# Contiguous one-hot tables, later transposes, and a rearranged start and seam in a scan-plus-experts kernel

**Trace summary.** The page is one execution under the profiler, slowest core; times in us unless marked ns, Lnnn a source line. Parts: engine busy times, 40 slices in busy tenths (PEclk is TensorE's granted clock), DMA queues, the critical chain, the costliest instruction groups (busy, mean ns, idle before and its releaser), DMA issues.

```text
span 1428.7 us, 23191 instructions
## 1 busy us (share of the span) xinstructions
PE 1200.1 (84%) x7363; PEld 729.2 (51%) x7363; DVE 1076.9 (75%) x1742; ACT 742.4 (52%) x1213; POOL 700.1 (49%) x431
## 2 busy tenths in 40 slices
PE   5777777777776776599999999999998898898985
PEld 1212222222221232277774478777776777677763
DVE  3789998999999999767871147667767776777773
ACT  5644734474457353352221036666666676666662
POOL 0656664566466856302441046555554544444442
PEclk8789898989798999879997699999999999999998
DMA  3500410142014200333462048888898998889873
GB/s 112 234 17 0 176 75 31 59 169 82 31 45 163 101 30 0 129 127 60 74 182 30 0 75 252 252 258 249 243 264 252 280 268 268 260 272 277 264 248 45
DMA packets 56568, 212.61 MB, mean 149 GB/s; under 512 B 7728, under 2 KB 7856, under 8 KB 45504
## 3 DMA queue, kind: packets, MB, share of 16 engines
q1 hardware_dynamic: 33920, 160.53, 32.8%
q0 software_dynamic: 22304, 49.82, 16.8%
q10 hardware_dynamic: 288, 1.57, 0.3%
HBM read 173.62 MB, written 38.27 MB: 148 GB/s over the span
## 4 chain that ended last, share of the span: by engine, by line
PE 43%; DVE 22%; issue 13%; DMA 12%; ACT 5%; POOL 2%; DVEq 2%; POOLq 0%; ACTq 0%; SPq 0%
PE pu L1054 21%; DVE dA L1198 11%; PE py L1067 8%; DMA out<-yb,dest 7%; PE yp L992 5%; DVE hc L1207 4%; DMA xg<-rows_dram,source 4%; PE pr L1106 3%; DVE u L1153 2%; PE tp L1076 2%; POOL out L659 2%; DVE stat L1135 1%; PE pp L912 1%; DVE yb L1300 1%; ACT dA L773 1%
## 5 line engine op out<-in xcount | busy, mean ns | idle before, releaser
L1054 PE MATMUL pu<-xT,up_hl 128*128 128x256 f16 (+3 forms) x4608 | 460.9, 263 | 1.4 <-ACT xT L859 1.3
L992 PE MATMUL yp<-hc,ident 128*128 128x512 f32 x512 | 315.4, 718 | 151.3 <-DVE hc L1207 151.0
L1054 PEld LDWEIGHTS pu<-xT,up_hl 128*128 128x128 f16 (+1 forms) x4608 | 422.0, 108 | 32.7 <-issue 2.6
L659 POOL DMA_INDIRECT out<-yb,dest x111 | 225.2, 2029 | 419.6 <-DVE yb L1300 348.9
L577 POOL TENSOR_TENSOR dBu<-du,Bb 128x1024 f32<-128x1024 f32 x128 | 300.9, 2352 | 188.4 <-DVE dA L1198 188.1
L1198 DVE TENSOR_TENSOR_SCAN dA<-dA,dBu 128x512 f32<-128x512 f32 x256 | 310.5, 1218 | 38.1 <-ACT dA L773 37.9
L992 PEld LDWEIGHTS yp<-hc,ident 128*128 128x128 f32 x512 | 88.1, 210 | 358.8 <-DVE hc L1207 345.5
L773 ACT ACTIVATE dA<-delta,negA 128x512 f32<-128x512 f32 x256 | 171.1, 686 | 143.0 <-DVE hc L1207 142.5
L1067 PE MATMUL py<-dn_hl,a_hl 128*128 128x512 f16 (+1 forms) x999 | 226.2, 379 | 0.0
L1269 DVE SCALAR_TENSOR_TENSOR up_hl<-up_raw,up_hl 128x704 f16<-128x704 f32 x200 | 177.5, 889 | 61.6 <-ACT up_hl L833 61.2
L1207 DVE TENSOR_TENSOR hc<-dA,Cb 128x512 f32<-128x512 f32 x256 | 170.9, 673 | 0.0
(11 more groups left out here) (175 smaller groups left out, 867.1 us busy)
## 6 DMA issues: line engine op xcount, KB each, us to landing
up_raw<-in_upT SPq DMA_DIRECT2D x50, 1408.0 KB, 6.3
dn_raw<-in_downA SPq DMA_DIRECT2D x50, 512.0 KB, 5.5
Bb<-bc_dram SPq DMA_DIRECT2D x16, 1024.0 KB, 4.7
Cb<-bc_dram SPq DMA_DIRECT2D x16, 1024.0 KB, 4.7
dn_raw<-in_downB SPq DMA_DIRECT2D x50, 192.0 KB, 6.4
out<-xs SPq DMA_DIRECT2D x16, 256.0 KB, 2.0
rows_dram<-row SPq DMA_DIRECT2D x16, 256.0 KB, 2.1
xg<-rows_dram SPq DMA_DIRECT2D x8, 512.0 KB, 4.5
```

What stands on the lines that cost most here:

```text
L659: pool.indirect_dma_start(out=out[:, :], out_offset=bass.IndirectOffsetOnAxis(ap=dest[:, b.s, t:t + 1], axis=0), in_=yb[:, b.s, t, :], in_ ...
L992: pe.matmul(yp[n % 2][:], ident[:], hc[:, r, :], start=False, stop=False, skip_group_check=True).then_inc(sum_done, 1)
L1054: mm = pe.matmul(pu[c][0:m, half * TB:half * TB + b.w], up_hl[:, b.s, w, k, half * I + at:half * I + at + m], xT[:, b.x, v * KT + k, 0:b.w ...
```

**Starting point.**

| | before |
|---|---|
| median time | 1431.91 us |
| profiled execution, its own time | 1430.46 us |
| its span in the trace | 1428.7 us |
| TensorE matmul busy | 1200.1 us (84%) |
| VectorE busy | 1076.9 us (75%) |
| ScalarE busy | 742.4 us (52%) |
| GpSimd busy | 700.1 us (49%) |
| chain that ended last: TensorE | 43% |
| chain: VectorE | 22% |
| chain: "issue" | 13% |
| chain: DMA | 12% |

**Task.**

```python
# first layer, on ctx (hidden states) and z = layernorm(x)
u = silu(conv(in_proj(ctx)) + conv_b)
dt_lo, Bm, Cm = split(x_proj(u))
delta = softplus(dt_proj(dt_lo) + dt_b)
state = state * exp(delta * A) + delta * u * Bm          # over 512 steps
y = (sum_n state * Cm + D * u) * silu(z)
x = x + y
# second layer, on h = layernorm(x), 2048 tokens
scores = softmax(h @ gate_w.T)                            # 16 experts
keep the best 2 of 4 groups, then the best 4 experts; normalise the weights
out = sum over experts e of cw[:, e] * swiglu(h @ up[e].T) @ down[e].T
out = out + swiglu(h @ shared_up.T) @ shared_down.T
x = x + out
```

**Modification.** The one-hot tables change from [.., column, k] to [k, .., column], so that the operands of each of the 64 matmuls are contiguous. In each block the transposes of the gathered rows come behind the next block's up products, and their copies behind its silu. The copy of the gather's indices moves from GpSimd to VectorE. The scan's delta, u and du share one tile, half of it free during the last batch; the shared expert's first weights and rows are loaded there, split after the scan, and its first up products run ahead of the last batch's normalised transposes and gating. At the start the moments and part of the silus come earlier, the weights are waited for in two groups, and a table with both exp and log is loaded by hand.

```diff
-        in_line = ...nc.sbuf_tensor("in_line", [P, P, KTN], BF16)
-        in_tile = ...nc.sbuf_tensor("in_tile", [P, NV, MAXT, KTN], BF16)
+        in_line = ...nc.sbuf_tensor("in_line", [P, KTN, P], BF16)
+        in_tile = ...nc.sbuf_tensor("in_tile", [P, KTN, NV, MAXT], BF16)
...
-                    values = in_tile[:].rearrange("p v a k -> p (v a) k")
+                    values = in_tile[:].rearrange("p k v a -> p k (v a)")
-                        mm = pe.matmul(pr[:, 0:NV * MAXT], in_line[:, :, k], values[:, :, k], ...
+                        mm = pe.matmul(pr[:, 0:NV * MAXT], in_line[:, k, :], values[:, k, :], ...
...
-                dve.tensor_tensor(in_tile[:, 1], in_tile[:, 0], cols3(t_kt[:], MAXT), ALU.mult)
+                dve.tensor_tensor(in_tile[:, :, 1], in_tile[:, :, 0], rows3(t_kt[:], MAXT), ALU.mult)
...
             def turn(cur, nxt, after):                       # TensorE
+                if nxt:
+                    up(nxt)
                 if after is not None and after.turned:
                     turn_xg(after)
-                if nxt:
-                    up(nxt)
                 down(cur)
...
-            for c in range(LC):                              # TensorE at the seam, before scan_over
-                turn_xn(NB - 1, c, 2)
-                ...gate...
             scan_over(pe)
             pe.wait_ge(route_const, 2)
             turn_xg(blk(0))
             up(blk(0))
+            for c in range(LC):
+                turn_xn(NB - 1, c, 2)
+                ...gate...
...
-            scan_over(sp)                                    # the loads at the seam
+            sp.wait_ge(dA_ready, DS * ET * (NB - 1))
+            sp.wait_ge(dbu_ready, 8 * ET * (NB - 1))
+            sp.wait_ge(sum_done, DS * ET * (NB - 1))
             load_up(blk(0), E)
+            load_dn(blk(0), E)
+            sp.wait_ge(row_stored[0], 16 * LC)
+            load_xg(blk(0))
+            scan_over(sp)
             store_x2(NB - 1)
             load_xg(blk(2))
             for c in range(LC):
                 store_row(LC * (NB - 1) + c, c % 2)
             load_up(blk(1), E + 1)
...
             scan_over(act)                                   # ScalarE at the seam
+            for k in range(KT):
+                hi_up(blk(0), k)
+            take_xT(blk(0))
+            hi_dn(blk(0))
             for c in range(LC):
-                hi_up(blk(0), c)
                 high(NB - 1, c, 2)
                 copy_xnT(NB - 1, c, 2)
...
             for c in range(LC):                              # VectorE at the seam
                 add_x(NB - 1, c, 2)
+                lo_up(blk(0), c)
             moments(NB - 1)
             for c in range(LC):
                 low(NB - 1, c, 2)
-                lo_up(blk(0), c)
...
-                pool.tensor_copy(source[...], tok_of[...]).then_inc(source_ok, 1)   # in gather
+                dve.tensor_copy(source[...], tok_of[...]).then_inc(source_ok, 1)    # in point
...
+            act.preload_act_table_set(EXP_LN)                # at the start, after silu_u and silu_z
```

More of the change, by code:

```diff
@@ L55 @@
 WS = 64.0
+EXP_LN = "natural_log_exp_and_others"
 IC = [(c * P, min(P, I - c * P)) for c in range(-(-I // P))]
@@ L138, in pb @@
             return scan_mem.enter_context(nc.psum_tensor(name, [P, 512], F32))
+        ring = sb("ring", [P, 2, 3, ET, L])
+        delta, u, du = [ring[:, :, i] for i in range(3)]
         Bb = sb("Bb", [P, DS, L])
@@ L147, in build @@
         hc = sb("hc", [P, 4, L])
-        delta = sb("delta", [P, 2, ET, L])
-        u = sb("u", [P, 2, ET, L])
-        du = sb("du", [P, 2, ET, L])
         xs = sb("xs", [P, 2, LC, H])
@@ L173, in sb @@
             return ctx.enter_context(nc.sbuf_tensor(name, shape, dt))
-        up_raw = sb("up_raw", [P, 2, KT, 2 * I])
-        dn_raw = sb("dn_raw", [P, 2, NC, H])
+        up_raw = [sb("up_raw0", [P, KT, 2 * I])]
+        dn_raw = [sb("dn_raw0", [P, NC, H])]
+        xg = [sb("xg0", [P, BT, RW], F16)]
+        up_raw.append(sb("up_raw1", [P, KT, 2 * I]))
+        dn_raw.append(sb("dn_raw1", [P, NC, H]))
+        xg.append(sb("xg1", [P, BT, RW], F16))
         up_hl = sb("up_hl", [P, 2, 2, KT, 2 * I], F16)
@@ L244, in build @@
         before = sb("before", [P, P])
-        xg = sb("xg", [P, 2, BT, RW], F16)
         inverse_mem = ExitStack()
         count_up = inverse_mem.enter_context(nc.sbuf_tensor("count_up", [P, P], BF16))
-        in_line = inverse_mem.enter_context(nc.sbuf_tensor("in_line", [P, P, KTN], BF16))
-        in_tile = inverse_mem.enter_context(nc.sbuf_tensor("in_tile", [P, NV, MAXT, KTN], BF16))
+        in_line = inverse_mem.enter_context(nc.sbuf_tensor("in_line", [P, KTN, P], BF16))
+        in_tile = inverse_mem.enter_context(nc.sbuf_tensor("in_tile", [P, KTN, NV, MAXT], BF16))
         inverse_mem.close()
@@ L264, in build @@
         w_in = sem("w_in")
+        cw_in = sem("cw_in")
         ctx_in = sem("ctx_in")
@@ L388, in part @@
         def part(buf, b, e):
-            return buf[:].rearrange("p b e l -> p (b e l)")[:, bass.ds(e * L + (b % 2) * (ET * L), L)]
+            return buf[:, b % 2].rearrange("p e l -> p (e l)")[:, bass.ds(e * L, L)]
         def prev_of(b):
@@ L427, in _ @@
             sp.dma_start(inp_w[:], in_projT).then_inc(inp_in, 16)
-            for dst, src in ((xp_w[:], x_projT), (dt_w[:], dt_projT), (taps[:], conv_w),
-                             (cbias[:], conv_b), (dtbias[:], dt_b), (alog[:], A_log), (Dcol[:], D),
-                             (gate_w[:], gateT)):
+            for dst, src in ((taps[:], conv_w), (cbias[:], conv_b), (alog[:], A_log), (Dcol[:], D)):
+                sp.dma_start(dst, src).then_inc(cw_in, 16)
+            for dst, src in ((xp_w[:], x_projT), (dt_w[:], dt_projT), (dtbias[:], dt_b), (gate_w[:], gateT)):
                 sp.dma_start(dst, src).then_inc(w_in, 16)
@@ L489, in load_up @@
                 wait(sp, up_lo, b.wn * KT - KT)
-                sp.dma_start(up_raw[:, b.s], upT[bass.ds(e, 1)].squeeze(0)).then_inc(up_in[b.s], 16)
+                sp.dma_start(up_raw[b.s][:], upT[bass.ds(e, 1)].squeeze(0)).then_inc(up_in[b.s], 16)
             def load_dn(b, e):
                 wait(sp, dn_lo, b.wn - 1)
-                sp.dma_start(dn_raw[:, b.s, 0:2, :], downA[bass.ds(e, 1)].squeeze(0)).then_inc(dn_in[b.s], 16)
-                sp.dma_start(dn_raw[0:IC[-1][1], b.s, 2, :], downB[bass.ds(e, 1)].squeeze(0)).then_inc(dn_in[b.s], 16)
+                sp.dma_start(dn_raw[b.s][:, 0:2, :], downA[bass.ds(e, 1)].squeeze(0)).then_inc(dn_in[b.s], 16)
+                sp.dma_start(dn_raw[b.s][0:IC[-1][1], 2, :], downB[bass.ds(e, 1)].squeeze(0)).then_inc(dn_in[b.s], 16)
             def load_xg(b):
                 wait(sp, tr_done, b.q - BT)
-                sp.dma_start(xg[:, b.x, :, :].bitcast(U32),
+                sp.dma_start(xg[b.x][:].bitcast(U32),
                              rows_dram[b.q * P:b.q * P + TB, :].rearrange("(t p) c -> p t c", p=P)).then_inc(xg_row[b.x], 16)
-            scan_over(sp)
+            sp.wait_ge(dA_ready, DS * ET * (NB - 1))
+            sp.wait_ge(dbu_ready, 8 * ET * (NB - 1))
+            sp.wait_ge(sum_done, DS * ET * (NB - 1))
             load_up(blk(0), E)
-            store_x2(NB - 1)
+            load_dn(blk(0), E)
             sp.wait_ge(row_stored[0], 16 * LC)
             load_xg(blk(0))
+            scan_over(sp)
+            store_x2(NB - 1)
             load_xg(blk(2))
-            load_dn(blk(0), E)
             for c in range(LC):
@@ L637, in gather @@
             def gather(b):
-                if isinstance(b.n, int) and b.n == NSB:
-                    pool.wait_ge(slots_ready, 1)
                 pool.wait_ge(tr_done, b.q - b.bt_prev)
-                pool.tensor_copy(source[:, b.s, 0:b.bt], tok_of[:, bass.ds(b.m - BT * NSB, b.bt)]).then_inc(source_ok, 1)
                 pool.wait_ge(source_ok, b.n - (NSB - 1))
@@ L645, in gather @@
                 for t in range(b.bt):
-                    pool.indirect_dma_start(out=xg[:, b.s, t, :].bitcast(U32), out_offset=None,
+                    pool.indirect_dma_start(out=xg[b.s][:, t, :].bitcast(U32), out_offset=None,
                                             in_=rows_dram[:, :],
@@ L681, in _ @@
         def _(act):
+            act.preload_act_table_set(EXP_LN)
             act.dma_start(ctxs[:], ctxT[0]).then_inc(ctx_in, 16)
             act.dma_start(xs[:, 0], x[0]).then_inc(x_in, 16)
-            act.wait_ge(w_in, 16 * 8)
+            act.wait_ge(cw_in, 16 * 4)
             act.activation(alog[:], alog[:], ACT.Exp).then_inc(act_const, 1)
@@ L707, in silu_first, with silu_z @@
                 act.activation(u[:, 0, e], u[:, 0, e], ACT.Silu).then_inc(u_ready if e == ET - 1 else u_first, 1)
-            def silu_z(b):
+            def silu_z(b, tiles=range(ET)):
                 act.wait_ge(norm_ok, max(1, 2 * b))
-                for e in range(ET):
+                for e in tiles:
```

(86 more changed lines are left out.)

**After the run.** The edit cost 8.8% of the run time.

The changed kernel takes 1557.49 us (median of four runs, 1555.5 to 1559.22) against 1432.11 us of the kernel before, measured with it: a ratio of 1.088 with a 95% interval of 1.0851 to 1.0908. It is 125 us slower.

A forecast was written before the change was run, and what follows sets the result against it. Four places carried the sum, the largest the inversion, where TensorE is on the path alone. The terms -34 + 2 - 8 + 9 - 14 = -45 us from 1431.9 gave 1387 us, range 1371 to 1404.

The forecast's parts named there:

- the one on the routed blocks: Routed blocks: transposing behind the up products and GpSimd losing a copy cut TensorE's 32.5 us wait for rows; 14 us less.
- The forecast that the write-backs would bind next: Routed blocks: write-backs, each waiting for the one before, bind soon after, so only half was taken: 14 us less.
- The inversion: Routing table's inversion: contiguous operands bring 64 matmuls from 44.83 us to about 10.7 us; some 34 us less, on the path.
- Half speed for the four multiplications: Building the inversion's values: broadcasting along the innermost axis may run VectorE at half speed; 2 us given back.
- The seam: Scan to shared blocks: first up products ahead of the transposes delay rows and second weights; 9 us more.
- The start, with the table loads of later batches: Start and later batches: moments, silus and ScalarE table loads move into gaps; 8 us less.
- The strongest way to a slower end: Inversion stays at 44.8 us, seam loses 15 us, late transposes stall each up product: about 1438 us; slower 0.03.

**Why the prediction was wrong.**

The main cause of the slowdown is the place of the index copy. The change moved it from GpSimd to the start of VectorE's turn, behind the weighing of y (VectorE's scaling of a block's down products) of the turn before. That weighing waits for the down products, so the copy, and the gather behind it, come a turn later than before, and TensorE, done with its up products, waits for rows. GpSimd waited 306.1 us for the copy, TensorE 150.5 us for gathered rows (32.5 before), and the routed blocks, the stage behind the inversion, grew from 619.4 to 768.9 us. Of these 149.5 us some 119 are idle time of TensorE, and some 31 are the same products run slower, at a granted clock of 0.89 in place of 0.97. With only this copy put back on GpSimd the kernel took 1396.5 us; with it left on VectorE but made for the block three ahead, a whole turn earlier, 1388.4 us. So it is the place in the order, not the engine.

The step that failed is the one on the routed blocks: that transposing behind the up products would give the rows one product's time more, and that "GpSimd loses a copy", for 14 us less together. The removal of a GpSimd instruction was priced as a gain; when VectorE would come to its new copy was not asked. GpSimd made the copy for a block right behind the write-backs of the block four turns earlier; VectorE came to it only behind the weighing of y one block later, and so behind that block's down products. In the changed kernel this one term came to +149.5 us in place of -14.

The rest of that step is about right once the copy is on time. With the copy put back on GpSimd, and the transposes back ahead of the up products as well, the kernel took 1401.3 us against 1396.5 with the copy alone put back, with overlapping intervals; by stages the late transposes save 8.7 us in the routed blocks and cost 5.4 us in the shared ones. With the copy a turn earlier on VectorE the routed stage was 18.5 us shorter than before. The forecast that the write-backs would bind next is borne out: in that kernel GpSimd waits 96.7 us for one write-back behind another, in the kernel before 34.5 us, and write-backs make up 29% of the routed stage's chain in place of 16%.

The other terms, by the two traces:

- The inversion was forecast to fall by 34 us; it fell from 44.83 to 10.87 us, by 34.0. Its 64 matmuls of 395 columns come at 0.170 us each in place of 0.70. In the old layout both operands stepped 64 elements of 2 bytes. The Trainium skill, "SBUF — State Buffer", section "Door 1: The DMA port swizzle", says that each access that crosses to a new 16-byte line pays a penalty. The trace agrees with it. Both operands changed together, so which of them held it back was not separated.
- Half speed for the four multiplications that build the inversion's values was forecast and came: 5.42 us each in place of 2.78. Their broadcast operand now repeats along the innermost axis. The Trainium skill, "VectorE: DVE Perf Modes", section "What auto-detection actually checks", gives an instruction of two sources the faster mode if every tensor is 16-bit and has a step of one. The trace agrees with it.
- The shared blocks, from the second up products to the inversion, were given only the 2 us for these multiplications and grew by 12.1 us, nearly all of it in three turns (0.9 us of each is a set of transposes that changed sides). The first grew by 3.6 us; its up products took 10.35 us in place of 7.86. The fifth grew by 3.3 us; with the transposes ahead of the up products it took its 11.75 us of before again. The ninth grew by 4.9 us; two of the multiplications stand there ahead of the gating, and the next up products began at 751.46 after a wait of 3.99 us. With the transposes ahead, the last two turns still grew by 4.2 us together, and two of the multiplications stand ahead of the gating there too; so the 2 us were too small, and the late transposes' cost in these blocks was left out of the sum.
- The seam, between the scan and the shared blocks, was forecast to lose 9 us and lost 6.8, in the way described: the first up products ran from 601.40 us and the rows behind them, so the second block's weights were asked for at 619.22, 33.0 us after the scan's last gated product in place of 21.2 us.
- The start, with the table loads of later batches, was forecast to save 8 us; by the end of the scan the changed kernel was 5.7 us ahead.

The sum without the routed blocks is -20.8 us, against -31 forecast. The strongest way to a slower end that the prediction named was an inversion that stays slow, a seam that loses more and late transposes that stall each up product; the main cause was none of the three.

**What to carry to other kernels.**

When a small producer moves to another engine, ask first what stands ahead of it in that engine's program and which wait there ends last; its own duration (0.16 us here, against 0.78 us on GpSimd) says next to nothing. A copy that feeds a gather is worth moving further ahead where its buffers allow it: here one block further ahead turned a loss of 8.8% into a gain of 3.2%. And one part of a change can hide what another costs: the late transposes looked like the suspect, and yet they hid about 330 us of the late copy.

**What the runs showed of the hardware that was not expected.**

Starting the same gather took GpSimd longer in the changed kernel: the median of one was 1962 ns, 1173 ns before, and the landing took 6.1 us in place of 5.1. With only the transposes put back it was 1711 ns, and in the other runs at most 1278 ns. In the kernel with the copy back on GpSimd that copy in turn took a median of 1782 ns, for at most two elements per partition; in the kernel before it was 778 ns, and with the transposes put back ahead of the up products as well it was 776 ns. So the same small copy took more than twice as long when only the order of the other engines' work around it was different. What in the overlap makes the difference was not tried.

TensorE's clock fell in the middle of the strided inversion of before, although the profile shows TensorE busy throughout. From the windows of before (columns as above) and, last, of after:

```profile
764.50:770.00 5.50, 5.50 (x9) 1.39 (x8) 0.73 (x1) 0.00 (x0) 2.65 (x2) 1.00 0.73 90
770.00:776.00 6.00, 6.00 (x10) 1.47 (x9) 0.00 (x0) 0.00 (x0) 0.00 (x0) 0.52 0.03 5
776.00:806.00 30.00, 30.00 (x44) 7.75 (x43) 0.00 (x0) 0.00 (x0) 0.00 (x0) 0.50 0.00 0
...
778.00:789.00 11.00, 11.00 (x69) 6.51 (x67) 0.88 (x2) 0.00 (x0) 2.44 (x2) 1.00 0.37 48
```

The granted clock was 1.00, the upper level, from 764.5 to 770 us and 0.50, the lower level, from 776 to 806 us. The strided matmuls did not become slower by it: the median duration of one in the trace, where they overlap, was 885 ns from 764.3 to 770 us and 890 ns from 790 to 800 us. The up products behind the inversion began at the lower level and took 8.86 us in place of 7.86. With contiguous operands the clock stayed at its upper level through the inversion, and the up products behind it took 7.86 us.
